# Pair products a step ahead, four products then three halvings on VectorE, and part of the first up product ahead of the logits

## The chip, the cores and the metric

One NeuronCore of a Trainium2 chip runs the whole program. The metric is the device time of one execution in microseconds (us). The engines are TensorE (PE in the rows, its weight loads PEld), VectorE (DVE), ScalarE (ACT), GpSimd (POOL) and SyncE (SP), which here only issues DMAs. They meet through semaphores that the program names itself.

## The reference

A block of two parts on 16 sequences of 128 x 256 in float32. `k` and `v` are the same tensor, so the outer products of a head's 8 rows are symmetric.

```python
x = x + xattn(ctx, ctx, layernorm(x), ssm_kernel, D, 8)
x = x + ffn(layernorm(x), w_gate, W1, b1, W2, b2)
# xattn, for each of 16 heads, 8 rows i, j and 256 positions:
kv  = einsum('bhil,bhjl->bijhl', k, v)
out = causal_conv(kv, ssm_kernel) + kv * D       # along the 256 positions
y   = einsum('bijhl,bhil->bjhl', out, q)
# ffn, 8 experts of 256 -> 128 -> 256, the two best of a softmax router:
h = gelu(x @ W1[e] + b1[e]);  out += combine[:, e] * (h @ W2[e] + b2[e])
```

## The kernel before

The 16 sequences are four groups (g = 0 to 3) of four. A group's attention has eight steps s of two heads each. For one step GpSimd and ScalarE form the pair products `kv` in a ring of four (`pairs`, the function with the line `kv<-kx`, and `square`). TensorE convolves them with Toeplitz matrices, head by head, into two banks `y_ps` (`convolve`). VectorE multiplies each head by q with two instructions (`times_q`: `z<-y_ps,qx`) and sums over the rows by halving `z`: `fold` k = 0 adds 32 + 32 columns (rows 128x512), k = 1 adds 16 + 16 (128x256). GpSimd makes the third halving (8 + 8, 128x128) and the last addition into `o_sb` (`folds`), then the pair products of a later step. After step 7, TensorE transposes `o_sb` (`attention_T`), VectorE adds it to x (`residual`) and takes the moments of the second norm (`norm2`), GpSimd takes rs and sh from them, ScalarE applies the norm (`normed`, xn2), TensorE transposes it, ScalarE copies it (`xh`, high part of the split float32) and VectorE subtracts (`lows`: `xl`, the low part).

From there the second half runs: 16 small matmuls for the logits (`logits`), the router on VectorE, a chain of 25 small instructions that wait for each other by the semaphore `route` (`router_max`, `router_top`, `router_combine`) with two exponentials on ScalarE between them, the up products (`up`, six matmuls for one expert, `m_ps`), the gelus (`hg`), the transposed combine weights (`combine_T`, `cT`), their spread over the experts (`spread`, `ob_ps`), the weighting (`weigh`: `hw<-hg,ob_ps`) and the down products. `up(e)` for e >= 2 waits until ScalarE has read the bank of e - 2, so `up(0, 2)` waits for `gelu(0, 0)`, and in ScalarE's queue that gelu stands behind the router's two exponentials.

Each engine has its program written out by hand in three parts: `opening()`, which holds group 0's attention and steps 0 to 5 of group 1 together with group 0's router and first experts, a loop of two iterations for groups 1 and 2 (each with the next group's attention in between), and the last group. The change is in the opening alone. There the weights are split too: `weight_low` exists on three engines. TensorE's and ScalarE's make `w1l`, the low part of W1, and GpSimd's makes `w2l`, the low part of W2, in four pieces of 128x512 with both operands in SBUF.

What holds a ring: `z` and `kv` have four slots. A pair product of step s waits for the convolution of step s - 4, a product by q of step s waits for `o_sb` of step s - 4, and the convolution of head h waits for the product by q of head h - 2.

Of the kernel before, what the change touches and what calls it, by code (L numbers as in the profile page):

```python
# [24 lines left out]
NC = L // P  # L25
# [5 lines left out]
HS = 2  # L31
# [11 lines left out]
def block_kernel(nc, x, k_src, toep_src, d_src, wgate, w1, b1t, w2, b2, out):  # L43
# [7 lines left out]
    with ctx:  # L51
# [235 lines left out]
        def _(pe):  # L287
# [43 lines left out]

            def combine_T(n):

                pe.wait_ge(route, (n + 1) * ROUTE)
                for t in range(GB):
                    last = nc.tensor.transpose(tr_ps[1][:, t * P:(t + 1) * P],
                                               comb2[:, t].rearrange("p a r -> p (a r)"), ident[:])
                last.then_inc(cT_ps, 1)
# [92 lines left out]
            def opening():  # L431

                pe.wait_ge(consts, 1)
                inputs_T(0)
                for s in range(6):
                    convolve(0, s, True)
                weight_low(0)
                convolve(0, 6, True)
                weight_low(1)
                convolve(0, 7, True)  # L440
                weight_low(2)
                inputs_T(1)
# [95 lines left out]
        def _(act):  # L538
# [70 lines left out]
            def opening():  # L609
# [20 lines left out]
                for j in range(3):  # L630
                    weight_low(j)
                    square(1, j)
                inputs(1, 0)
                inputs(1, 1)
                square(1, 3)
                weight_low(3)
                square(1, 4)
# [69 lines left out]
        def _(dve):  # L707
# [53 lines left out]
            def fold(g, s, k):  # L761
# [3 lines left out]
                else:  # L765
                    dve.wait_ge(fold1, g * STEPS + s + 1)
# [3 lines left out]
                                        ALU.add).then_inc((fold1, fold2)[k], 1)  # L770
# [137 lines left out]
            def opening():  # L908
# [9 lines left out]
                attend(0, 0)  # L918
                add_diagonal(3)
                for s in range(1, 6):  # L920
                    attend(0, s)
# [8 lines left out]
                attend(1, 1)  # L930
                attend(1, 2)
                lows(0)
                attend(1, 3)
# [3 lines left out]
                attend(1, 4)  # L937
                weigh(0, 0, first=True)
                attend(1, 5)
# [63 lines left out]
        def _(pool):  # L1003
# [24 lines left out]
            def folds(g, s):  # L1028
# [3 lines left out]
                pool.wait_ge(fold2, n)  # L1032
                nc.gpsimd.tensor_tensor(zz[:, :, 0:8], zz[:, :, 0:8], zz[:, :, 8:16], ALU.add).then_inc(fold3, 1)  # L1033
# [33 lines left out]
            def opening():  # L1067
# [28 lines left out]
                folds(0, 5)  # L1096
                folds(0, 6)
                folds(0, 7)
                pairs(1, 1)
                pairs(1, 2)  # L1100
# [74 lines left out]
```

## Time and profile before

| | |
|---|---|
| median of 3 runs | 215.36 us (215.35 to 216.15) |
| the profiled execution | 215.18 us, of which the span is 213.5 us |
| busy, share of the span | PE 92%, DVE 81%, POOL 54%, ACT 45% |
| mean granted clock of TensorE | 0.984 of full speed |

The span goes from the first to the last instruction. Matmul ends are modelled, so PE's share is not its share of peak. Times in the rows count from the start of the span. The opening lasts to about 61 us on TensorE and 65 us on VectorE, whose next 46 us are one iteration of the loop.

### The profile page before, as it was taken

The page shows a single profiled execution, that of the slowest core. Times are in us where ns is not written, and L with a number is a line of the kernel's source. Part 1 is how long each engine was busy: PE and PEld are TensorE (multiplying, and loading weights), DVE is VectorE, ACT ScalarE, POOL GpSimd, SP SyncE. Part 2 cuts the span into 40 slices and gives each one's busy share as a digit, 9 for nine tenths or more (in the row PEclk, how much of TensorE's full clock was granted, in tenths as well). Part 3 has the DMA queues.
Part 4 walks back from the last instruction along what each step waited for, and adds up shares of the span by engine and source line. Part 5 has one row for each costly group of instructions (what it writes and reads, how often), then busy time and mean ns, then how long its engine had stood idle before and what let it go on. Part 6 is the DMA issues. An engine that isn't in the chain of part 4 may idle for free.

```text
span 213.5 us, 3689 instructions
## 1 busy us (share of the span) xinstructions
PE 195.6 (92%) x1116; PEld 162.2 (76%) x1116; DVE 172.0 (81%) x468; ACT 96.0 (45%) x199; POOL 114.3 (54%) x147
## 2 busy tenths in 40 slices
PE   7878798788999799999998999999997898999995
PEld 7855466567877479898886688898885898988894
DVE  6799999899969999986789999958799863834721
ACT  2572555260645393803542774505534344447600
POOL 6886887786099797461155885560346520009000
PEclk9999999997899999999999999999999699999999
DMA  6999320020023000000420000001000000010011
GB/s 171 370 371 317 103 69 7 2 75 3 0 74 100 0 3 0 0 7 22 147 74 0 0 0 0 0 25 49 25 0 3 0 2 26 27 49 0 0 51 50
DMA packets 10014, 11.86 MB, mean 56 GB/s; under 512 B 1168, under 2 KB 8464, under 8 KB 10000
## 3 DMA queue, kind: packets, MB, share of 16 engines
q1 hardware_dynamic: 9728, 11.43, 16.9%
q10 hardware_dynamic: 272, 0.26, 0.4%
q8 instruction: 7, 0.11, 0.3%
q14 instruction: 7, 0.06, 0.1%
HBM read 9.59 MB, written 2.10 MB: 55 GB/s over the span
## 4 chain that ended last, share of the span: by engine, by line
PE 44%; DVE 35%; issue 10%; ACT 4%; POOL 3%; DMA 2%; DVEq 1%; ACTq 0%
DVE z L769 8%; PE m_ps L291 6%; DVE z L752 6%; PE m_ps L293 6%; PE m_ps L292 6%; PE y_ps L317 6%; DVE z L759 5%; DVE st L722 5%; ACT xn L563 4%; DVE hw L874 3%; PE y_ps L318 3%; PE ob_ps L348 2%; DVE x_sb L789 2%; DMA x_sb<-x 2%; PE tr_ps L412 2%
## 5 line engine op out<-in xcount | busy, mean ns | idle before, releaser
L317 PE MATMUL y_ps<-kv,toep 128*128 128x320 f32 x128 | 46.8, 447 | 5.1 <-DVE z L759 4.6
L769 DVE TENSOR_TENSOR z<-z 128x512 f32<-128x512 f32 x64 | 44.2, 696 | 0.1
L1033 POOL TENSOR_TENSOR z<-z 128x128 f32<-128x128 f32 x32 | 17.1, 533 | 47.5 <-DVE z L769 47.5
L1026 POOL TENSOR_TENSOR kv<-kx 128x512 f32<-128x512 f32 x32 | 34.5, 1082 | 0.0
L1044 POOL TENSOR_TENSOR hl<-hw,hh 128x512 fp32r<-128x512 f32 x16 | 21.9, 1386 | 19.7 <-ACT hh L590 19.7
L590 ACT CAST hh<-hw 128x512 fp32r<-128x512 f32 x32 | 19.5, 625 | 28.3 <-DVE hw L874 28.3
L752 DVE TENSOR_TENSOR z<-y_ps,qx 128x320 f32<-128x320 f32 x64 | 30.7, 480 | 1.7 <-PE y_ps L318 1.6
L318 PEld LDWEIGHTS y_ps<-kv,toep 128*128 128x128 f32 x128 | 24.3, 190 | 10.2
L874 DVE TENSOR_TENSOR hw<-hg,ob_ps 128x512 f32<-128x512 f32 x32 | 21.3, 681 | 11.5 <-PE ob_ps L348 9.4
L317 PEld LDWEIGHTS y_ps<-kv,toep 128*128 128x128 f32 x128 | 20.9, 189 | 10.5 <-issue 6.1
L318 PE MATMUL y_ps<-kv,toep 128*128 128x160 f32 x128 | 27.8, 299 | 0.0
L584 ACT ACTIVATE hg<-m_ps,b_sb 128x512 f32<-128x512 f32 x32 | 21.8, 694 | 13.2 <-PE m_ps L293 13.1
L291 PE MATMUL m_ps<-xh,w1h 128*128 128x512 f32 x64 | 26.7, 417 | 0.0
L293 PE MATMUL m_ps<-xh,w1l 128*128 128x512 f32 x64 | 25.7, 401 | 0.0
L292 PE MATMUL m_ps<-xl,w1h 128*128 128x512 f32 x64 | 25.6, 400 | 0.0
L759 DVE TENSOR_TENSOR z<-y_ps,qx 128x192 f32<-128x192 f32 x64 | 21.9, 343 | 0.0
L563 ACT ACTIVATE xn<-x_sb,sh,rs 128x256 f32<-128x256 f32 (+1 forms) x32 | 16.6, 590 | 10.3 <-POOL sh L1009 10.3
L1039 POOL TENSOR_TENSOR o_sb<-z 128x128 f32<-128x128 f32 x32 | 19.5, 610 | 2.7 <-POOL z L1033 0.3
L1007 POOL TENSOR_TENSOR rs<-mo,half 128x4 f32<-128x4 f32 x8 | 9.6, 1196 | 11.1 <-DVE mo L730 11.1
L348 PE MATMUL ob_ps<-cT,pickr 128*128 128x512 f32 x32 | 13.0, 448 | 2.3 <-DVE hw L874 2.3
L291 PE MATMUL m_ps<-w2h,hh 128*128 128x256 f32 x48 | 14.8, 308 | 0.0
L293 PEld LDWEIGHTS m_ps<-xh,w1l 128*128 128x128 f32 x64 | 12.4, 194 | 2.9
(133 smaller groups left out, 422.3 us busy)
## 6 DMA issues: line engine op xcount, KB each, us to landing
kx<-k SPq DMA_DIRECT2D x8, 384.0 KB, 3.2
toep<-ssm SPq DMA_DIRECT2D x4, 512.0 KB, 8.4
out<-x_sb SPq DMA_DIRECT2D x16, 128.0 KB, 1.7
x_sb<-x SPq DMA_DIRECT2D x3, 512.0 KB, 7.1
hw<-w SPq DMA_DIRECT2D x2, 512.0 KB, 12.3
pick<-w SPq DMA_DIRECT2D x1, 512.0 KB, 8.5
x_sb<-w SPq DMA_DIRECT2D x1, 512.0 KB, 5.6
x_sb<-x ACTq DMA_DIRECT2D x1, 256.0 KB, 3.2
```

The costliest lines, as they stand in the source:

```text
L291: nc.tensor.matmul(o, ah, bh, start=start, stop=False)
L292: nc.tensor.matmul(o, ah, bl, start=False, stop=False)
L293: return nc.tensor.matmul(o, al, bh, start=False, stop=stop)
L317: nc.tensor.matmul(yp[:, 0:2 * n], toep[:, h, 0:P], k, start=True, stop=False)
L318: nc.tensor.matmul(yp[:, n:2 * n], toep[:, h, P:2 * P], k[:, 0:n], start=False, stop=True).then_inc(y_ok, 1)
L563: nc.scalar.activation(dst[:, b, :], x_sb[:, batches(g, b, 1), :].rearrange("p b l -> p (b l)"), ACT.Identity, bias=sh[:, b:b + 1], scale= ...
L752: nc.vector.tensor_tensor(rows[:, :, 0:NPAIR].rearrange("p c (d i) -> p c d i", d=ND), yv, q_far, ALU.mult)
L759: nc.vector.tensor_tensor(mirror, yv[:, :, 1:ND - 1, :], q_near, ALU.mult).then_inc(z_ok, 1)
L769: nc.vector.tensor_tensor(zz[:, :, 0:n], zz[:, :, 0:n], zz[:, :, n:2 * n], ALU.add).then_inc((fold1, fold2)[k], 1)
L874: nc.vector.tensor_tensor(hw[:, e % RING, :], hg[:, e % RING, :], ob_ps[e % 2][:], ALU.mult).then_inc(hw_ok, 1)
L1026: nc.gpsimd.tensor_tensor(dst, near, far, ALU.mult).then_inc(kv_ok, 1)
L1044: nc.gpsimd.tensor_tensor(hl[:, e, :], hw[:, e % RING, :], hh[:, e, :].bitcast(F32), ALU.subtract).then_inc(hl_ok, 1)
```

## The change

VectorE: `attend_packed` takes the place of `attend` in the opening. A step is no longer product, halving, product, halving, but two heads' products (four instructions) and then the halvings: k = 0 of the step before, k = 2 of the step before that, k = 1 of the step before. The halving k = 2, 13 of them in the opening, moves from GpSimd to VectorE. GpSimd: pair products 4 of either group are formed ahead of the first `folds`, so each later one is a step further ahead. The last three pieces of `w2l` move from behind `pairs(1, 7)` to behind `pairs(1, 6)`, ahead of `folds(1, 2)`. TensorE: four of the six matmuls of the first up product (`up_high`, which need `xh` and the weights only) go ahead of the logits, two (`up_low`) behind them; the third and fourth piece of `w1l` move behind `attention_T`, with ScalarE's copies of them.

```diff
@@ TensorE
+            def up_high():
+                pe.wait_ge(wl_ok, CHUNKS)
+                pe.wait_ge(xh_ok, NC)
+                for c in range(NC):
+                    nc.tensor.matmul(m1_ps[0][:], w1h[:, c, 0, :], xh[:, c, :], start=c == 0, stop=False)
+                    nc.tensor.matmul(m1_ps[0][:], w1l[:, c, 0, :], xh[:, c, :], start=False, stop=False)
+            def up_low():
+                for c in range(NC):
+                    t = nc.tensor.matmul(m1_ps[0][:], w1h[:, c, 0, :], xl[:, c, :], start=False, stop=c == NC - 1)
+                t.then_inc(m1_ok, 1)
...
-                weight_low(2)
                 inputs_T(1)
                 convolve(1, 0)
                 attention_T(0, True)
+                weight_low(2)
+                convolve(1, 1)
                 weight_low(3)
-                convolve(1, 1)
...
+                up_high()
                 logits(0, range(GB))
-                pe.wait_ge(wl_ok, CHUNKS)
-                up(0, 0)
+                up_low()
                 up(0, 1)
@@ VectorE
+            def attend_packed(g, s):
+                for k in range(HS):
+                    times_q(g, s * HS + k)
+                if s:
+                    fold(g, s - 1, 0)
+                if s > 1:
+                    fold(g, s - 2, 2)
+                if s:
+                    fold(g, s - 1, 1)
...
-                attend(0, 6)
-                attend(0, 7)
-                attend_rest(0)
-                attend(1, 0)
+                attend_packed(0, 6)
+                attend_packed(0, 7)
+                fold(0, STEPS - 1, 0)
+                fold(0, STEPS - 2, 2)
+                fold(0, STEPS - 1, 1)
+                fold(0, STEPS - 1, 2)
+                attend_packed(1, 0)
...
-                attend(1, 5)
+                attend_packed(1, 5)
+                fold(1, 4, 2)
@@ GpSimd, folds
-                pool.wait_ge(fold2, n)
-                nc.gpsimd.tensor_tensor(zz[:, :, 0:8], zz[:, :, 0:8], zz[:, :, 8:16], ALU.add).then_inc(fold3, 1)
+                if not packed:
+                    pool.wait_ge(fold2, n)
+                    nc.gpsimd.tensor_tensor(zz[:, :, 0:8], zz[:, :, 0:8], zz[:, :, 8:16], ALU.add).then_inc(fold3, 1)
@@ GpSimd, opening
                 pairs(0, 2)
                 pairs(0, 3)
-                for s in range(4):
-                    folds(0, s)
-                    pairs(0, s + 4)
-                folds(0, 4)
+                pairs(0, 4)
+                for s in range(3):
+                    folds(0, s, True)
+                    pairs(0, s + 5)
+                folds(0, 3, True)
...
                 pairs(1, 3)
-                for s in range(4):
-                    folds(1, s)
-                    pairs(1, s + 4)
-                for j in range(1, CHUNKS):
-                    weight_low(j)
-                folds(1, 4)
+                pairs(1, 4)
+                for s in range(3):
+                    if s == 2:
+                        for j in range(1, CHUNKS):
+                            weight_low(j)
+                    folds(1, s, True)
+                    pairs(1, s + 5)
+                folds(1, 3, True)
+                folds(1, 4, True)
```

VectorE's program between the low part of group 0 (`xl`) and the first instruction of the router (`lg_sb`), step 3 of group 1. Before:

```order
L899 TENSOR_TENSOR xl<-tr_ps1,xh 128x512
L752 TENSOR_TENSOR z<-y_ps0,qx 128x8x40
L759 TENSOR_TENSOR z<-y_ps0,qx 128x8x3x8
L769 TENSOR_TENSOR z<-z 128x16x32
L752 TENSOR_TENSOR z<-y_ps1,qx 128x8x40
L759 TENSOR_TENSOR z<-y_ps1,qx 128x8x3x8
L769 TENSOR_TENSOR z<-z 128x16x16
L815 TENSOR_REDUCE lg_sb<-tr_ps1 128x32
```

The same place of the changed kernel:

```order
L926 TENSOR_TENSOR xl<-tr_ps1,xh 128x512
L768 TENSOR_TENSOR z<-y_ps0,qx 128x8x40
L775 TENSOR_TENSOR z<-y_ps0,qx 128x8x3x8
L768 TENSOR_TENSOR z<-y_ps1,qx 128x8x40
L775 TENSOR_TENSOR z<-y_ps1,qx 128x8x3x8
L785 TENSOR_TENSOR z<-z 128x16x32
L785 TENSOR_TENSOR z<-z 128x16x8
L785 TENSOR_TENSOR z<-z 128x16x16
L842 TENSOR_REDUCE lg_sb<-tr_ps1 128x32
```

The halvings now stand together, with the short one of GpSimd (128x16x8) between them, and all three are ahead of the router.

GpSimd's program from the second `o_sb` of group 1 to the end of the opening (`kv` pair products, `w2l` the low part of W2). Before:

```order
L1033 TENSOR_TENSOR z<-z 128x16x8
L1039 TENSOR_TENSOR o_sb<-z 128x2x8x8
L1026 TENSOR_TENSOR kv<-kx 128x16x32
L1051 TENSOR_TENSOR w2l<-pick,w2h 128x512
L1051 TENSOR_TENSOR w2l<-x_sb,w2h 128x512 x2
L1033 TENSOR_TENSOR z<-z 128x16x8
L1039 TENSOR_TENSOR o_sb<-z 128x2x8x8
```

The same stretch of the changed kernel:

```order
L1071 TENSOR_TENSOR o_sb<-z 128x2x8x8
L1057 TENSOR_TENSOR kv<-kx 128x16x32
L1083 TENSOR_TENSOR w2l<-pick,w2h 128x512
L1083 TENSOR_TENSOR w2l<-x_sb,w2h 128x512 x2
L1071 TENSOR_TENSOR o_sb<-z 128x2x8x8
L1057 TENSOR_TENSOR kv<-kx 128x16x32
L1071 TENSOR_TENSOR o_sb<-z 128x2x8x8 x2
```

In the first listing the row `kv<-kx` ahead of `w2l` is `pairs(1, 7)` and `folds(1, 3)` stands before it. In the second it is `pairs(1, 6)`, `folds(1, 1)` stands before it, and `folds(1, 2)` comes after `w2l`.

TensorE's program from the last convolution ahead of the logits (`y_ps1`) to the up products (`m1_ps`), of the changed kernel:

```order
L318 MATMUL y_ps1<-kv,toep 128x160
L337 MATMUL m1_ps0<-xh,w1h 128x512
L338 MATMUL m1_ps0<-xh,w1l 128x512
L423 MATMUL tr_ps1<-wgr,xh 128x16 x2
L426 MATMUL tr_ps1<-wgr,xl 128x8 x2
L343 MATMUL m1_ps0<-xl,w1h 128x512 x2
L291 MATMUL m1_ps1<-xh,w1h 128x512
```

Two of the four high matmuls and one of the four tiles of logits are listed. Before, all six matmuls into `m1_ps0` stood behind the logits.

## Rows read from the trace of the kernel before

**Rows 1.** The page: the span, and the chain that ended last, by engine.

```profile
span 213.5 us, 3689 instructions
...
PE 44%; DVE 35%; issue 10%; ACT 4%; POOL 3%; DMA 2%; DVEq 1%; ACTq 0%
```

**Rows 2.** The timeline of VectorE, group 0's steps: start, duration, engine, line, operation.

```profile
18.05 0.41 DVE L769 TENSOR_TENSOR z<-z 128x256 f32<-128x256 f32 x1
18.39 0.48 DVE L752 TENSOR_TENSOR z<-y_ps,qx 128x320 f32<-128x320 f32 x1
...
24.10 0.48 DVE L752 TENSOR_TENSOR z<-y_ps,qx 128x320 f32<-128x320 f32 x1
...
24.77 0.68 DVE L769 TENSOR_TENSOR z<-z 128x512 f32<-128x512 f32 x1
...
26.03 1.01 DVE L769 TENSOR_TENSOR z<-z 128x256 f32<-128x256 f32 x1
26.96 0.48 DVE L752 TENSOR_TENSOR z<-y_ps,qx 128x320 f32<-128x320 f32 x1
```

**Rows 3.** The timeline of GpSimd, the same steps.

```profile
14.43 2.49 POOL L1026 TENSOR_TENSOR kv<-kx 128x512 f32<-128x512 f32 x2
...
24.79 0.97 POOL L1039 TENSOR_TENSOR o_sb<-z 128x128 f32<-128x128 f32 x1
25.72 1.04 POOL L1026 TENSOR_TENSOR kv<-kx 128x512 f32<-128x512 f32 x1
```

**Rows 4.** The timeline of VectorE and GpSimd at the end of group 0.

```profile
34.54 1.61 DVE L769 TENSOR_TENSOR z<-z 128x256 f32<-128x256 f32 x3
...
36.96 0.46 POOL L1039 TENSOR_TENSOR o_sb<-z 128x128 f32<-128x128 f32 x1
...
38.16 1.28 DVE L789 TENSOR_TENSOR x_sb<-x_sb,tr_ps 128x512 f32<-128x512 f32 x2 [0.47 <-PE tr_ps L388]
```

**Rows 5.** The timeline of VectorE from the low part through the router.

```profile
47.34 1.28 DVE L899 TENSOR_TENSOR xl<-tr_ps,xh 128x512 fp32r<-128x512 f32 x2
...
50.95 0.21 DVE L815 TENSOR_REDUCE lg_sb<-tr_ps 128x32 f32<-128x64 f32 x1
...
52.32 0.91 DVE L834 SCALAR_TENSOR_TENSOR rest<-oh,lexp 128x32 f32<-128x32 f32 x1
...
53.86 0.16 DVE L841 TENSOR_TENSOR tdif<-raw,lrec 128x4 f32<-128x4 f32 x1
...
56.33 0.22 DVE L861 TENSOR_TENSOR comb<-comb,combh 128x64 f32<-128x64 f32 x1
```

**Rows 6.** One line of the source over the whole program: nanoseconds, min/median/max.

```profile
L834 DVE SCALAR_TENSOR_TENSOR rest<-oh,lexp x4: 191/192/911, 52.3 to 183.2; 128x32 f32<-128x32 f32 x4
```

**Rows 7.** The timeline of GpSimd, from the router to the end of the opening.

```profile
52.12 1.06 POOL L1026 TENSOR_TENSOR kv<-kx 128x512 f32<-128x512 f32 x1
...
60.84 1.27 POOL L1051 TENSOR_TENSOR w2l<-pick,w2h 128x512 fp32r<-128x512 f32 x1
62.06 3.20 POOL L1051 TENSOR_TENSOR w2l<-x_sb,w2h 128x512 fp32r<-128x512 f32 x2
```

**Rows 8.** The timeline of ScalarE: the first two gelus.

```profile
55.57 1.26 ACT L584 ACTIVATE hg<-m_ps,b_sb 128x512 f32<-128x512 f32 x2
```

**Rows 9.** The timeline of TensorE: `up(0, 2)` begins, and `convolve(1, 5)`.

```profile
56.47 0.50 PE L291 MATMUL m_ps<-xh,w1h 128*128 128x512 f32 x1
...
60.27 0.70 PE L317 MATMUL y_ps<-kv,toep 128*128 128x320 f32 x2
```

**Rows 10.** Stretch of TensorE: length, busy (instructions), granted clock, DMA share, GB/s.

```profile
50.70:55.00 4.30, 4.30 (x13) 0.60 0.01 4
```

**Rows 11.** The timeline of VectorE: a halving, the low part of b2, the loop's first product.

```profile
63.28 0.85 DVE L769 TENSOR_TENSOR z<-z 128x256 f32<-128x256 f32 x1
...
64.76 0.78 DVE L886 TENSOR_TENSOR b2r<-b_sb,b2r 32x256 fp32r<-32x256 f32 x1
65.57 0.49 DVE L752 TENSOR_TENSOR z<-y_ps,qx 128x320 f32<-128x320 f32 x1
```

More of the change, by code:

```diff
@@ L629, in opening @@
                 square(0, 7)
-                for j in range(3):
+                for j in range(2):
                     weight_low(j)
                     square(1, j)
+                square(1, 2)
                 inputs(1, 0)
@@ L635, in opening @@
                 square(1, 3)
+                weight_low(2)
+                square(1, 4)
                 weight_low(3)
-                square(1, 4)
                 square(1, 5)
@@ L765, in fold @@
                 else:
-                    dve.wait_ge(fold1, g * STEPS + s + 1)
+                    dve.wait_ge((fold1, fold2)[k - 1], g * STEPS + s + 1)
                 n = 32 >> k
@@ L769, in fold @@
                 nc.vector.tensor_tensor(zz[:, :, 0:n], zz[:, :, 0:n], zz[:, :, n:2 * n],
-                                        ALU.add).then_inc((fold1, fold2)[k], 1)
+                                        ALU.add).then_inc((fold1, fold2, fold3)[k], 1)
             def attend(g, s):
@@ L917, in opening @@
                 add_diagonal(2)
-                attend(0, 0)
+                attend_packed(0, 0)
                 add_diagonal(3)
                 for s in range(1, 6):
-                    attend(0, s)
+                    attend_packed(0, s)
                 weight_low(wgr[:, :, 1], wg_sb[:], wgr[:, :, 0], 1)
-                attend(0, 6)
-                attend(0, 7)
-                attend_rest(0)
-                attend(1, 0)
+                attend_packed(0, 6)
[5 more added lines that the diff above has]
+                attend_packed(1, 0)
                 residual(0)
@@ L929, in opening @@
                 norm2(0)
-                attend(1, 1)
-                attend(1, 2)
+                attend_packed(1, 1)
+                attend_packed(1, 2)
                 lows(0)
-                attend(1, 3)
+                attend_packed(1, 3)
                 router_max(0)
@@ L936, in opening @@
                 router_combine(0)
-                attend(1, 4)
+                attend_packed(1, 4)
                 weigh(0, 0, first=True)
-                attend(1, 5)
+                attend_packed(1, 5)
+                fold(1, 4, 2)
                 weigh(0, 1)
@@ L1026, in pairs, with folds @@
                 nc.gpsimd.tensor_tensor(dst, near, far, ALU.mult).then_inc(kv_ok, 1)
-            def folds(g, s):
+            def folds(g, s, packed=False):
                 zz = z[:, s % RING].rearrange("p h c w -> p (h c) w")
                 n = g * STEPS + s + 1
-                pool.wait_ge(fold2, n)
-                nc.gpsimd.tensor_tensor(zz[:, :, 0:8], zz[:, :, 0:8], zz[:, :, 8:16], ALU.add).then_inc(fold3, 1)
+                if not packed:
+                    pool.wait_ge(fold2, n)
+                    nc.gpsimd.tensor_tensor(zz[:, :, 0:8], zz[:, :, 0:8], zz[:, :, 8:16], ALU.add).then_inc(fold3, 1)
                 pool.wait_ge(fold3, n)
@@ L1090, in opening @@
                 pairs(0, 3)
-                for s in range(4):
-                    folds(0, s)
-                    pairs(0, s + 4)
-                folds(0, 4)
+                pairs(0, 4)
[3 more added lines that the diff above has]
+                folds(0, 3, True)
                 pairs(1, 0)
-                folds(0, 5)
-                folds(0, 6)
-                folds(0, 7)
+                folds(0, 4, True)
                 pairs(1, 1)
+                folds(0, 5, True)
+                folds(0, 6, True)
+                folds(0, 7, True)
                 pairs(1, 2)
```

## The prediction

> **What bounds the kernel now.** I read the page's chain first [rows 1]: 44% of the span lies on TensorE and 35% on VectorE, so either engine's delay reaches the end if it comes where that engine leads. In order of time the chain is on VectorE from the first steps to the low part at 47.3 us, then on TensorE (logits, up products, combine weights, `convolve(1, 5)`) until 61 us, then on VectorE again. The loop behind it is untouched, and TensorE has hardly any idle time in it. So the change is worth what it does to one moment: when VectorE enters the loop, 65.57 us now [rows 11]. What is gained or lost there is carried to the end.
>
> Then I read the steps of the opening on VectorE and GpSimd side by side. A head's two products take 0.67 us (24.10 to 24.77), the halving k = 0 takes 0.61 (0.68 less the 0.07 by which neighbours overlap, which 18.05 + 0.41 against 18.39 shows), and k = 1 takes 0.34 when free [rows 2]. The same k = 1 at 26.03 took 1.01 us. GpSimd's pair product ran from 25.72 to 26.76 [rows 3], and 26.76 + 0.34 is where the halving ended. The other way round, `o_sb` at 24.79 took 0.97 us against 0.46 in [rows 4], because VectorE's halving had begun at 24.77. A product by q, which reads PSUM, never shows this. So two-operand work from SBUF on VectorE and work of GpSimd take turns, and the later one waits for the whole of the other. The period of a step is 26.96 - 24.10 = 2.86 us for 2.29 us of work.
>
> **The packed steps.** A short halving k = 2 is not in the trace on VectorE. Twice the columns cost 0.27 more from k = 1 to k = 0, so half of k = 1's should cost 0.20; its bounds are 0 and 0.34. A packed step is then 2 x 0.67 + 0.61 + 0.20 + 0.34 = 2.49 us of work. GpSimd's own round is `o_sb` 0.45, pair product 1.0, and the wait for the three halvings 1.15, together 2.6, so the period becomes 2.6 and a step gains 0.26. Over steps 2 to 6 of group 0 that is 1.3 us. Against it:
> - Step 1 has a third pair product in its way. The two at 14.43 end at 16.92 [rows 3], the third at 17.9, and only then come the first two halvings, 0.95 us: step 2 begins at about 18.87 against 18.39 [rows 2]. Cost 0.5.
> - The low part of the gate weights, two operands from SBUF, stands right behind a block of halvings, when `o_sb` is waiting. Cost up to 0.45, which I take.
> - The tail. Now the halvings of step 7 follow each other from 34.54 [rows 4] and the last `o_sb` ends at 37.42. In the new order the block of step 7 ends at about 34.7, and behind it come `o_sb` 0.45, k = 0 0.61, k = 2 0.20, k = 1 0.34, `o_sb` 0.45, k = 2 0.20 and the last `o_sb` 0.5: 37.5. VectorE's own products of group 1 then end at 38.3, and the residual, at 38.16 now [rows 4], begins there.
>
> So the residual comes 0.15 us later, not earlier; bounds -0.7 (no wait at the gate weights, GpSimd never first in the tail) and +0.6. Two more short halvings lie between it and the router, 0.4 us, with two pair products in the way as now. The router, at 50.95 [rows 5], begins at about 51.5.
>
> **The router.** This is the term that decides. After the block of halvings of step 3 GpSimd may go on: `o_sb`, a pair product of 1.0 us and three pieces of `w2l`. One piece is 1.27 us (60.84); the two at 62.06 took 3.20 with halvings in their way [rows 7]. It waits for nothing else: weights and convolution are long there. Before, it had only the pair product at 52.12 and was then idle until VectorE left the router. And that one pair product held VectorE up: the instruction on `rest` asked at 52.32, ended at 53.23 and took 0.91 us [rows 5], just past 52.12 + 1.06. Its four executions take 0.191 except this one [rows 6]. Most of the router's instructions have two SBUF operands and wait for the one before, so GpSimd finds the gap to begin its next piece, and each piece holds the next of them. From 51.95 on: 1.0 + 3 x 1.27 + three turns of a small instruction, 0.45, end at 57.2. Where `rest` ended at 53.23, it now ends at 57.4. If the first of the four goes by while only reductions run, it is 0.6 less. I take 3.9 us for all that hangs on the router.
>
> What hangs on it: `tdif` at 53.86 [rows 5] frees the second exponential, behind it the gelu table and `gelu(0, 0)` at 55.57, of about 0.65 [rows 8]. `up(0, 2)` began at 56.47 [rows 9], 0.3 us behind that gelu. It now begins at 60.3 to 60.4, +3.9. The combine weights (last at 56.33 [rows 5]) are ready at about 60.4, inside `up(0, 2)`. TensorE meanwhile has done `up_low`, `up(0, 1)` and `convolve(1, 4)` by 54.5 and stands for almost 6 us. The matmuls moved ahead of the logits, some 0.9 us, buy nothing: they shorten a wait for the gelu, even in a kernel whose router is not held up.
>
> **The clock.** In the stretch from 50.70 to 55.00 TensorE was granted 0.60 of full speed, between its levels of 1.2 and 2.4 GHz, right behind the sparse logits [rows 10]: 0.4 x 4.30 = 1.7 us lost. After a wait of 6 us I expect such a spell in `up(0, 2)` and what follows. It costs between 0 and 1.7; I take 1.0, as part of it falls in waits. By the Trainium skill (TensorE: Matmul & The Clock Gate, "What's actually happening") the low level is the default, which activity releases, so the wait would bring the full spell and the sum would be 0.7 higher. The trace shows a spell behind sparse work, and no idle stretch that long.
>
> **Into the loop.** `convolve(1, 5)`, at 60.27 [rows 9], moves by 3.9 + 1.0 = 4.9 to 65.2. From there to the loop's first product it was 5.30 us. In that stretch `w2l` is gone: the halving at 63.28 falls from 0.85 to 0.41, the low part of b2 at 64.76 from 0.78 to about 0.4 [rows 11], together 0.8 less. Two short halvings and a wait for the second head, 0.5, come in. Net -0.35.
>
> Sum: 3.9 + 1.0 - 0.35 = **4.55 us**. The router's later start is inside the 3.9. On the profiled execution's 215.18 us that is 219.7. This execution stands 0.18 below the median of 215.36, so I keep **219.7**.
>
> **The rivals.**
> 1. *The router is not held up* (20%). For it: 25 short instructions might slip in, and a reduction or a reciprocal has one operand. Against it: [rows 6]. Then `rest` even loses its 0.72 of today, against a start 0.55 later. `up(0, 2)` hangs on `gelu(0, 0)` and gains 0.2, and the entry into the loop gains 0.35: 214.6, no difference. **Faster** it becomes if also the packed steps run at VectorE's own 2.49 (another 0.11 each, 0.5 in all): 214.1. This is the opposite sign. The point that decides is how many of the four GpSimd instructions catch a router instruction: each costs 1.0 to 1.3 us, so one already eats the gain, 215.7, and two lose 1.9, 217.1.
> 2. *Only one or two catch it* (13%), because a small instruction asks first or the router starts later than I think: 215.7 to 217.1.
> 3. *The spell of low clock lasts* until `convolve(1, 5)` and beyond, or the loop is entered with TensorE so late that it, not VectorE, leads: up to 1.5 to 2 us more, 221.5. This lies inside my main case (67%), whose own range is 217.8 to 221.8.
>
> Beside the first rival: the Trainium skill (SBUF — State Buffer, "Who interferes with whom") says that a VectorE instruction with two SBUF inputs and a GpSimd instruction that reads SBUF exclude each other and that the second fully blocks, while trn2's reductions never contend. By that rule size is no protection, and this change, which fills GpSimd's idle time beside the router, loses. The trace agrees in its one instance, 0.911 against 0.191 us.
>
> **The numbers.** A measurement of this kernel tells about 0.5%, 1.08 us, from no change. Slower by more: 67% plus the larger part of rival 2, 9%: 76%. Within: the rest of rival 2 and half of rival 1: 12%. Faster: 12%. The range runs from 214.5, which takes in half of rival 1, to 221.8, the upper end of the main case.
>
> **What would show it.** In the profile after: pair products, then three halvings, at a period near 2.6 us; the residual within 0.7 us of 38.2; three pieces of `w2l` while the router runs, and router instructions of 0.8 to 1.3 us among those of 0.2, about four of them; TensorE idle for 5 to 6 us ahead of `up(0, 2)`, then low clock; the loop entered by VectorE at about 70 us; an iteration of the loop as long as before. I am wrong if small instructions of the router keep their 0.2 us beside `w2l`, or if the loop swallows the delay, which would need idle time on both leading engines that the chain does not show.

## The result, and the profile after

The changed kernel takes **220.38 us** (median of 5 runs, 219.71 to 221.63) against 215.45 (5 runs, 215.35 to 218.15): ratio 1.020, 95% interval 1.016 to 1.024, so 4.9 us slower. The profiled execution took 221.63 us, 1.25 above its median, with a span of 219.9 us against 213.5 before and a mean granted clock of 0.977. So the moments below come from the slowest of the five runs after, and their shifts add up to 6.4 us and not to 4.9. Executions of one kernel differ by up to 3.6 us here, often but not always with the mean granted clock (216.34 us at 0.992 and 215.13 at 0.984 are both of the kernel before), so times are compared by medians and the profiles are read for places.

| moment, us | before | after | shift | forecast shift |
|---|---|---|---|---|
| step 2 of group 0 begins, VectorE | 18.39 | 19.02 | +0.63 | +0.5 |
| residual | 38.16 | 37.33 | -0.83 | +0.15 |
| low part `xl` | 47.34 | 47.55 | +0.21 | |
| router begins | 50.95 | 51.21 | +0.26 | +0.55 |
| `rest` ended | 53.23 | 56.32 | +3.09 | +4.2 |
| `up(0, 2)` | 56.47 | 59.41 | +2.94 | +3.9 |
| `convolve(1, 5)` | 60.27 | 65.92 | +5.65 | +4.9 |
| VectorE enters the loop | 65.57 | 71.92 | +6.35 | +4.55 |
| from there to the end of the span | 147.93 | 147.98 | +0.05 | 0 |

All of the loss is made between 50 and 72 us, and the loop gives nothing of it back. The chain has the shares it had, 42% on TensorE and 35% on VectorE, against 44% and 35% in [rows 1].

```profile
span 219.9 us, 3690 instructions
PE 42%; DVE 35%; issue 8%; ACT 8%; POOL 4%; DMA 2%; DVEq 1%; ACTq 0%; POOLq 0%
```

VectorE in group 0, which answers to [rows 2, 4]: the period of a packed step is 26.41 - 23.95 = 2.46 us. The seven halvings behind the last step took 2.81 together, and the residual comes 0.83 earlier than before.

```profile
23.95 0.48 DVE L768 TENSOR_TENSOR z<-y_ps,qx 128x320 f32<-128x320 f32 x1
...
25.28 1.22 DVE L785 TENSOR_TENSOR z<-z 128x512 f32<-128x512 f32 x3
26.41 0.48 DVE L768 TENSOR_TENSOR z<-y_ps,qx 128x320 f32<-128x320 f32 x1
...
33.04 2.81 DVE L785 TENSOR_TENSOR z<-z 128x512 f32<-128x512 f32 x7
...
37.33 1.28 DVE L816 TENSOR_TENSOR x_sb<-x_sb,tr_ps 128x512 f32<-128x512 f32 x2
```

Behind the residual, two halvings of group 1 (0.61 + 0.34 us when free) take 2.34 us beside two pair products of GpSimd:

```profile
42.82 2.34 DVE L785 TENSOR_TENSOR z<-z 128x512 f32<-128x512 f32 x2
```

```profile
42.40 2.48 POOL L1057 TENSOR_TENSOR kv<-kx 128x512 f32<-128x512 f32 x2
```

TensorE at the end of group 0 waits 2.02 us for `o_sb` (0.57 before, when a piece of `w1l` stood ahead of `attention_T`) and is then granted 0.67 of its speed from 36.60 to 41.70. The second row of the second fence belongs to the stretch from `up(0, 2)` on. Its columns are length, busy time with instructions, granted clock, DMA share and GB/s.

```profile
36.64 1.09 PE L402 MATMUL tr_ps<-ident,o_sb 128*128 128x128 f32 x8 [2.02 <-POOL o_sb L1071]
...
59.41 0.79 PE L291 MATMUL m_ps<-xh,w1h 128*128 128x512 f32 x1 [5.02 <-ACT hg L598]
...
65.92 0.70 PE L317 MATMUL y_ps<-kv,toep 128*128 128x320 f32 x2
```

```profile
36.60:41.70 5.10, 5.06 (x18) 0.67 0.00 2
59.30:65.40 6.10, 5.99 (x16) 0.51 0.07 7
```

The router on VectorE, and GpSimd beside it; these answer to [rows 5 to 7].

```profile
51.21 0.21 DVE L842 TENSOR_REDUCE lg_sb<-tr_ps 128x32 f32<-128x64 f32 x1
...
51.67 0.98 DVE L844 TENSOR_TENSOR lsub<-lg_sb,lmax 128x32 f32<-128x32 f32 x1
52.69 1.19 DVE L856 SCALAR_TENSOR_TENSOR eqr<-lsub,rank_sb 128x32 f32<-128x32 f32 x1
53.91 0.18 DVE L857 TENSOR_REDUCE first<-eqr 128x4 f32<-128x32 f32 x1
54.13 0.97 DVE L853 TENSOR_TENSOR oh<-rank_sb,first 128x32 f32<-128x32 f32 x1
55.14 1.18 DVE L861 SCALAR_TENSOR_TENSOR rest<-oh,lexp 128x32 f32<-128x32 f32 x1
...
56.95 0.16 DVE L868 TENSOR_TENSOR tdif<-raw,lrec 128x4 f32<-128x4 f32 x1
```

```profile
51.57 1.03 POOL L1057 TENSOR_TENSOR kv<-kx 128x512 f32<-128x512 f32 x1
52.57 1.26 POOL L1083 TENSOR_TENSOR w2l<-pick,w2h 128x512 fp32r<-128x512 f32 x1
53.79 2.48 POOL L1083 TENSOR_TENSOR w2l<-x_sb,w2h 128x512 fp32r<-128x512 f32 x2
```

Read the two side by side. Four VectorE instructions of 0.19 us take 0.98, 1.19, 0.97 and 1.18, and the first, second and fourth end within 0.06 us of the end of a GpSimd instruction (52.60, 53.83, 56.27). Four GpSimd instructions, four held. The reduction at 53.91 takes 0.18 beside a piece of `w2l`. By the Trainium skill (SBUF — State Buffer, "Who interferes with whom") a VectorE instruction with two SBUF inputs contends with a GpSimd instruction that reads SBUF, while on trn2 reductions never do; the rows agree, 0.97 to 1.19 against 0.18.

The end of the opening, which answers to [rows 11]. The low part of b2, 0.78 us before, stands 1.18 us: the loop's first pair product on GpSimd runs from 70.58 to 71.62 beside it.

```profile
68.41 1.68 DVE L785 TENSOR_TENSOR z<-z 128x512 f32<-128x512 f32 x4
...
70.71 1.18 DVE L913 TENSOR_TENSOR b2r<-b_sb,b2r 32x256 fp32r<-32x256 f32 x1
71.92 0.49 DVE L768 TENSOR_TENSOR z<-y_ps,qx 128x320 f32<-128x320 f32 x1
```

```profile
70.58 1.04 POOL L1057 TENSOR_TENSOR kv<-kx 128x512 f32<-128x512 f32 x1
```

### The profile page after: what moved, and what is told of

Its sections match the earlier page's. It is cut to its first block, busy times and chain, and to the rows that moved or that the text cites. A ratio compares the mean times of both kernels' runs of the same rounds, so it can differ in the third digit from the quotient of the medians.

```text
span 219.9 us, 3690 instructions
## 1 busy us (share of the span) xinstructions
PE 196.5 (89%) x1116; PEld 162.6 (74%) x1116; DVE 176.2 (80%) x481; ACT 95.8 (44%) x199; POOL 106.3 (48%) x134
## 4 chain that ended last, share of the span: by engine, by line
PE 42%; DVE 35%; issue 8%; ACT 8%; POOL 4%; DMA 2%; DVEq 1%; ACTq 0%; POOLq 0%
DVE z L785 8%; PE m_ps L291 6%; PE y_ps L317 6%; DVE z L768 6%; PE m_ps L292 6%; PE m_ps L293 6%; DVE z L775 4%; ACT xn L577 4%; DVE st L738 4%; DVE hw L901 3%; PE y_ps L318 3%; PE ob_ps L362 2%; POOL o_sb L1071 2%; DMA x_sb<-x 2%; PE ob_ps L291 1%
## 5 line engine op out<-in xcount | busy, mean ns | idle before, releaser
L785 DVE TENSOR_TENSOR z<-z 128x256 f32<-128x256 f32 (+2 forms) x77 | 43.6, 592 | 0.2
L1057 POOL TENSOR_TENSOR kv<-kx 128x512 f32<-128x512 f32 x32 | 33.9, 1066 | 0.0
L318 PEld LDWEIGHTS y_ps<-kv,toep 128*128 128x128 f32 x128 | 24.6, 192 | 10.5 <-issue 0.6
L1071 POOL TENSOR_TENSOR o_sb<-z 128x128 f32<-128x128 f32 x32 | 18.6, 585 | 26.0 <-DVE z L785 24.4
L291 PE MATMUL m_ps<-xh,w1h 128*128 128x512 f32 x62 | 26.2, 422 | 5.0 <-ACT hg L598 5.0
L1065 POOL TENSOR_TENSOR z<-z 128x128 f32<-128x128 f32 x19 | 10.6, 556 | 36.9 <-DVE z L785 36.9
L317 PEld LDWEIGHTS y_ps<-kv,toep 128*128 128x128 f32 x128 | 21.7, 194 | 8.6 <-issue 5.8
L293 PE MATMUL m_ps<-xh,w1l 128*128 128x512 f32 x62 | 25.1, 405 | 0.0
L291 PEld LDWEIGHTS m_ps<-xh,w1h 128*128 128x128 f32 x62 | 12.2, 197 | 7.5 <-ACT hg L598 5.7
L291 PE MATMUL ob_ps<-w2h,hh 128*128 128x256 f32 x48 | 14.1, 293 | 1.2 <-DVE hw L901 1.1
```

Of the source, the lines that this page charges most:

```text
L291: nc.tensor.matmul(o, ah, bh, start=start, stop=False)
L293: return nc.tensor.matmul(o, al, bh, start=False, stop=stop)
L317: nc.tensor.matmul(yp[:, 0:2 * n], toep[:, h, 0:P], k, start=True, stop=False)
L318: nc.tensor.matmul(yp[:, n:2 * n], toep[:, h, P:2 * P], k[:, 0:n], start=False, stop=True).then_inc(y_ok, 1)
L785: nc.vector.tensor_tensor(zz[:, :, 0:n], zz[:, :, 0:n], zz[:, :, n:2 * n], ALU.add).then_inc((fold1, fold2, fold3)[k], 1)
L1057: nc.gpsimd.tensor_tensor(dst, near, far, ALU.mult).then_inc(kv_ok, 1)
```

## The experiments

Ratios are to runs of the kernel before on the same chip. In the diffs + and - stand against the kernel that is named. The moment at which VectorE enters the loop is called the entry below.

**w2l moved back (e1).** The theory is that `w2l` beside the router makes the loss. The three pieces go behind `folds(1, 3)`, all else as after.

```diff
                     if s == 2:
-                        for j in range(1, CHUNKS):
+                        for j in range(1, 1):
                             weight_low(j)
                     folds(1, s, True)
                     pairs(1, s + 5)
                 folds(1, 3, True)
+                for j in range(1, CHUNKS):
+                    weight_low(j)
                 folds(1, 4, True)
```

> The changed kernel with the last three pieces of w2l behind pairs(1, 7) and folds(1, 3) again, where the kernel before has them; all else as changed. Theory (GpSimd's pieces hold the router up): one of the four long router instructions is left, held by the pair product; tdif moves from 56.95 us to about 53.5, up(0, 2) from 59.4 to about 56, no wait of 5 us on TensorE and so little low clock there: 214 to 216 us. Rival (the packed steps or the reordered up product cost the time): it stays within 1 us of the changed kernel's 220.4.

Measured 219.13 us, ratio 1.0147 [1.0119, 1.0175]. Of the router the expectation held: only one instruction is held there (0.98), `rest` takes 0.19, `tdif` comes at 53.80 and `up(0, 2)` at 56.26, as early as before. Of the time it missed. In the new order `folds(1, 3)` has to wait for VectorE's halvings of step 5, so `w2l` came 5 us later than in [rows 7] and lay beside the first instructions of the loop:

```profile
65.08 0.57 POOL L1071 TENSOR_TENSOR o_sb<-z 128x128 f32<-128x128 f32 x1 [4.82 <-DVE z L785]
65.61 1.32 POOL L1083 TENSOR_TENSOR w2l<-pick,w2h 128x512 fp32r<-128x512 f32 x1
66.89 3.16 POOL L1083 TENSOR_TENSOR w2l<-x_sb,w2h 128x512 fp32r<-128x512 f32 x2
```

From the entry (67.24) to the end of the span it is 150.06 us here, 2.1 more than in after. Most of this lies ahead of the loop's first residual, which comes 14.05 us behind the entry against 12.62. So `w2l` costs there too. The clock was low too, 0.70 from 37 to 42 us and 0.76 from 54 to 60. So this placement is no clean undoing; e5 comes nearer to one.

**w2l alone (e2).** Before, with only the pieces moved to behind `pairs(1, 6)`.

```diff
-                for s in range(4):
+                for s in range(3):
                     folds(1, s)
                     pairs(1, s + 4)
-                for j in range(1, CHUNKS):
-                    weight_low(j)
+                    if s == 2:
+                        for j in range(1, CHUNKS):
+                            weight_low(j)
+                folds(1, 3)
+                pairs(1, 7)
                 folds(1, 4)
```

> The kernel before with one part of the change: the three pieces of w2l behind pairs(1, 6) instead of pairs(1, 7). Theory: three router instructions behind the one on rest are held, about 1.2 us each; tdif comes some 2.4 us later, the combine weights 3.5 us later; less is in VectorE's way behind the router: 217 to 219.5 us. Rival (the move of w2l is free where VectorE's instructions are small): within 0.5% of 215.45 us.

Measured 216.70, ratio 1.0053 [1.003, 1.0076], just under what was expected. Each piece does hold a router instruction, `tdif` among them (the pair product holds `rest`, the three pieces hold the three long ones below it):

```profile
52.27 0.92 DVE L834 SCALAR_TENSOR_TENSOR rest<-oh,lexp 128x32 f32<-128x32 f32 x1
...
53.62 0.78 DVE L840 TENSOR_TENSOR raw<-second,lrec 128x4 f32<-128x4 f32 x1
54.43 1.21 DVE L841 TENSOR_TENSOR tdif<-raw,lrec 128x4 f32<-128x4 f32 x1
55.56 0.18 DVE L843 TENSOR_TENSOR eq<-rest,second 128x32 f32<-128x32 f32 x1
55.78 1.14 DVE L844 TENSOR_TENSOR eqr<-eq,rank_sb 128x32 f32<-128x32 f32 x1
```

But the pieces start later against the router, 1.73 us behind its first small instruction (53.10 - 51.37) where after has 0.90 (52.57 - 51.67), and the last hold falls behind `tdif`, where only the combine weights hang on it. `gelu(0, 0)` came 1.6 us late (57.19 against [rows 8]) and the loop was entered 0.93 late. The clock was full from 54 us on; the spell behind the logits was there as in [rows 10], 0.65.

**One piece beside the router (e3).** After, with one piece left there and two behind `folds(1, 3)`.

```diff
-                        for j in range(1, CHUNKS):
+                        for j in range(1, 2):
                             weight_low(j)
...
                 folds(1, 3, True)
+                for j in range(2, CHUNKS):
+                    weight_low(j)
```

> The changed kernel with one piece of w2l ahead of folds(1, 2) and two behind pairs(1, 7) and folds(1, 3). Theory (every GpSimd instruction holds one router instruction for its own length): exactly two long router instructions instead of four; tdif at about 54.5 us, 2.4 us ahead of the changed kernel; time between e1 and the changed kernel, about 216 to 217.5 us. Rival (GpSimd's share of the time beside the router counts, not how often it meets it): nothing sharp about the number of long instructions.

Measured 218.66 (216.24 to 219.39), ratio 1.010 [1.0049, 1.0152]. The time missed: 216 to 217.5 was expected, and in the median it is not told apart from e1. The count is exact: two GpSimd instructions, two held, and `tdif` at 55.07, between 53.80 (e1) and 56.95 (after).

```profile
51.56 0.98 DVE L844 TENSOR_TENSOR lsub<-lg_sb,lmax 128x32 f32<-128x32 f32 x1
52.58 1.19 DVE L856 SCALAR_TENSOR_TENSOR eqr<-lsub,rank_sb 128x32 f32<-128x32 f32 x1
...
54.25 0.19 DVE L861 SCALAR_TENSOR_TENSOR rest<-oh,lexp 128x32 f32<-128x32 f32 x1
```

Two of its six executions took 216.2 and 216.4 us at a mean clock of 0.991, four 218.6 to 219.4 at 0.976. It is one program, and what the records show to differ is the clock granted: about 2.5 us between the two groups.

**Matmuls into the wait (e4).** After, with 22 matmuls whose result nobody reads while TensorE waits for the gelu.

```diff
                 convolve(1, 4)
+                for _ in range(22):
+                    nc.tensor.matmul(ob_ps[0][:], w1h[:, 0, 0, :], xh[:, 0, :], start=True, stop=True)
                 up(0, 2)
```

> The changed kernel with 22 more matmuls of 512 columns on TensorE behind convolve(1, 4), into a bank that nobody reads, about 4.8 us at full clock, which lie in the wait for gelu(0, 0). They compute nothing that is used. Theory (the wait costs twice, the second time by a spell of low clock in up(0, 2), combine_T and up(0, 3)): granted clock 1.0 from 59.4 us on and convolve(1, 5) 2.5 to 2.9 us earlier, 217.5 to 218 us. Rival (the clock spell has another cause, or the loop gives the time back): within 0.5% of the changed kernel.

Measured 218.87, ratio 1.0134 [1.0108, 1.0159]. Four router instructions are held as in after, and `up(0, 2)` starts at 59.30. From there the clock is full, and `convolve(1, 5)` comes 2.8 us sooner than in after:

```profile
53.99 5.28 PE L472 MATMUL ob_ps<-xh,w1h 128*128 128x512 f32 x22
...
63.09 0.70 PE L317 MATMUL y_ps<-kv,toep 128*128 128x320 f32 x2
```

```profile
54.00:66.00 12.00, 11.96 (x56) 1.00 0.13 39
```

In the median it is 1.5 us, less than the 2.4 to 2.9 that was expected; of the profile's 2.8 us, 0.6 are lost again behind the entry (148.59 us to the end against 147.98).

**w2l behind the router, not behind a fold (e5).** After, with the pieces right behind `pairs(1, 7)`, ahead of `folds(1, 3)`.

```diff
-                    if s == 2:
-                        for j in range(1, CHUNKS):
-                            weight_low(j)
                     folds(1, s, True)
                     pairs(1, s + 5)
+                for j in range(1, CHUNKS):
+                    weight_low(j)
                 folds(1, 3, True)
```

> The changed kernel with the three pieces of w2l directly behind pairs(1, 7), ahead of folds(1, 3), so neither beside the router nor, as in e1, behind an o_sb that waits for a later step. Theory A (what is left of the loss in e1 is partly where e1 put w2l, beside the last halvings of the opening and the first of the loop): router as in e1, the loop entered at about 66.5 us and the first residual of the loop 13.4 us behind the low part of b2, as before, not 14.9; 217 to 217.8 us. Theory B (e1's loss is the clock spell alone): as e1, 219.1 within 0.5%.

Measured 216.67 (12 runs), ratio 1.0041 [1.0015, 1.0066]. This undoes one line of the change: 220.38 becomes 216.67, a little better than expected, and 3.7 of the 4.9 us are gone (3.4 if the ratios to before are compared). Of the two theories on e1 the first holds: the clock was not all of its loss. `tdif` is at 52.96, `weigh(0, 0)` at 59.22. Part of the difference between the two profiles is older than `w2l`: after had the slow stretch behind `attention_T`, e5's profiled execution had not, and its router begins at 49.99 against 51.21. e6 below had it too, with the router at 51.38, and spans 215.8 us against 219.9 (with 8 matmuls in the later wait), so this stretch is not what makes the loss. What is left stands behind it: from `weigh(0, 0)` to the entry it is 7.15 us against 5.28 before, and from there to the end 148.53 against 147.93. GpSimd works on `w2l` from 59.38 to 63.58, and VectorE's four halvings, 1.68 us in after, take 2.85; the low part of b2 meets the loop's first pair product as in after.

```profile
61.69 2.85 DVE L785 TENSOR_TENSOR z<-z 128x512 f32<-128x512 f32 x4
64.45 0.67 DVE L901 TENSOR_TENSOR hw<-hg,ob_ps 128x512 f32<-128x512 f32 x1
65.16 1.18 DVE L913 TENSOR_TENSOR b2r<-b_sb,b2r 32x256 fp32r<-32x256 f32 x1
```

```profile
60.62 2.96 POOL L1083 TENSOR_TENSOR w2l<-x_sb,w2h 128x512 fp32r<-128x512 f32 x2
...
65.02 1.04 POOL L1057 TENSOR_TENSOR kv<-kx 128x512 f32<-128x512 f32 x1
```

**The same with matmuls in the waits (e6, e7).** e6 is e5 with 8 such matmuls ahead of `up(0, 2)`; e7 has 8 more ahead of `attention_T(0)`.

```diff
                 convolve(1, 4)
+                for _ in range(8):
+                    nc.tensor.matmul(ob_ps[0][:], w1h[:, 0, 0, :], xh[:, 0, :], start=True, stop=True)
                 up(0, 2)
...
                 convolve(1, 0)
+                for _ in range(8):
+                    nc.tensor.matmul(ob_ps[0][:], w1h[:, 0, 0, :], chunks(w1h)[:, 0], start=True, stop=True)
                 attention_T(0, True)
```

> e5 with 8 more matmuls of 512 columns behind convolve(1, 4), into a bank that nobody reads, in the wait for gelu(0, 0) of about 2 us. Theory (the low clock behind that wait puts convolve(1, 5) 1.5 us late): granted clock 1.0 from 54 to 62 us, convolve(1, 5) at about 60.1 us, 1.2 to 1.5 us less than e5. Rival (the spell only moves on, or the time is given back in the loop): e5 within 0.5 us.

> e6 with 8 such matmuls also in the wait of 2 us ahead of attention_T. Theory (the low clock behind that wait holds up w1l, behind which ScalarE's normed stands, and eats the 0.8 us that the packed steps gained by the residual): xn starts 0.6 us earlier than in e6 and the router as much, the time 0.5 to 0.8 us less than e6 and at or under the kernel before, 214.8 to 215.8 us. Rival: the halvings and pair products on VectorE's side set the router's start, no gain over e6.

Measured 216.86, 1.004 [1.0016, 1.0064], and 216.77, 1.004 [1.0015, 1.0066]: no gain over e5, both expectations missed. In e7's profile the clock was 1.00 in both stretches, in e6's 0.66 from 37 to 42 us, where it has no matmuls to fill the wait. That stretch shows in the work behind it: `normed` began at 44.09 in e6 and at 42.72 in e7, the entry moved from 67.76 to 66.83 and the span from 215.8 to 215.0. But e6's profiled execution was 0.7 us above its median. In e5's the clock had been full without any of these matmuls (`normed` at 42.24), and the mean clocks of its twelve executions, 0.983 to 0.992, are those of e6 and e7. So there was, as far as the mean clock tells, little low clock in e5 for them to take away.

**The packed steps alone (e8).** e5 with TensorE and ScalarE as before: `w1l` pieces in the old order and `up(0, 0)` whole, behind the logits.

```diff
...
-                up_high()
                 logits(0, range(GB))
-                up_low()
+                pe.wait_ge(wl_ok, CHUNKS)
+                up(0, 0)
                 up(0, 1)
```

> The kernel before with the packed steps and the earlier pair products alone: w1l, the first up product and w2l stand where the kernel before has them (w2l ahead of folds(1, 3)). Theory: the residual 0.8 us earlier than before at 37.3; half of that is left at the router; up(0, 0) whole behind the logits keeps TensorE busy up to gelu(0, 0), so the low clock behind a wait does not come on the path: 214.5 to 215.8 us. Rival (packing itself costs, by more halvings on VectorE): 216 to 217 us.

Measured 216.73, ratio 1.0031 [1.0007, 1.0055], which is the rival's range. `w2l` stands ahead of `folds(1, 3)` here as in e5; in the kernel before it stands behind it. The split of `up(0, 0)` and the order of `w1l` are worth 0.06 us (e5 against e8), which no measurement here can tell from nothing. And packing without them is no gain, though its profile has the residual at 37.40 against 38.16. Its four halvings at the end take 2.50 us and the low part of b2 1.18, so from `weigh(0, 0)` to the entry it is 6.82 us, as in e5 far above the 5.28 of before.

**w2l spread out (e9).** After, with the pieces where GpSimd was idle: one behind `weight_low(0)`, one behind `pairs(1, 5)`, one behind `pairs(1, 7)`.

```diff
                 weight_low(0)
+                weight_low(1)
                 rstd_2(0)
...
-                    if s == 2:
-                        for j in range(1, CHUNKS):
-                            weight_low(j)
                     folds(1, s, True)
                     pairs(1, s + 5)
+                    if s == 0:
+                        weight_low(2)
+                weight_low(3)
                 folds(1, 3, True)
```

> The changed kernel with the three pieces of w2l each in another idle stretch of GpSimd: behind the first piece (39 us), behind pairs(1, 5) (49 us), behind pairs(1, 7) (59 us). Theory (what e5 still loses, it loses where w2l, o_sb and the loop's first pair product meet the four halvings and the low part of b2 at the end of the opening): the four halvings of step 5 take 1.7 us and not 2.85, the loop is entered about 1 us earlier than in e5 against weigh(0, 0), 215.4 to 216 us, no longer slower than before. Rival (the packed order needs its waits back in the loop whatever GpSimd does): as e5, 216.7 us within 0.3%.

Measured 217.25, ratio 1.0063 [1.0047, 1.0079]: a miss, and inside what the rival gave. The halvings at the end fall from 2.85 to 1.68 and `weigh(0, 0)` to `weigh(0, 1)` from 5.23 to 4.06 us, as expected. The clock goes with the missing gain: 0.69 from 37 to 42 us, 0.76 from 54 to 60, which e5's profiled execution did not have, and five of its six executions had a mean clock of 0.976, where none of e5's was under 0.983. Why these executions had it and those of e5 had not, no run shows.

**The low part of b2 earlier (e10), and matmuls with it (e11).** e10 is e9 with that instruction ahead of `weigh(0, 0)`, where VectorE waits; e11 adds e7's two groups of 8 matmuls.

```diff
                 attend_packed(1, 4)
+                weight_low(b2r[QR:2 * QR], b2_sb[QR:2 * QR], b2r[QR:2 * QR], PARTS)
                 weigh(0, 0, first=True)
                 attend_packed(1, 5)
                 fold(1, 4, 2)
                 weigh(0, 1)
-                weight_low(b2r[QR:2 * QR], b2_sb[QR:2 * QR], b2r[QR:2 * QR], PARTS)
```

> e9 with VectorE's low part of b2 ahead of weigh(0, 0), where VectorE waits 1.1 us for TensorE, instead of at the end of the opening, where it meets the loop's first pair product. Theory: it takes 0.4 us there in a wait, and its 1.18 us go at the entry into the loop, though the first halving of the loop may wait for the same pair product instead: 0.4 to 1.2 us less than e9, 214.4 to 215.4 us. Rival: the pair product holds the next halving by as much, no gain.

> e10 with the idle-filling matmuls of e7 (8 ahead of attention_T, 8 ahead of up(0, 2)). Theory (clock spells behind the two waits of 2 us, in some executions only): the slower of e10's executions go, median 0 to 0.6 us less. Rival: no difference, since e6 and e7 showed none against e5.

e10 measured 216.30 (213.91 to 217.48), ratio 0.9991 [0.9957, 1.0024], 0.95 us below e9 as expected, though the time itself is above the 214.4 to 215.4 that stood there. **e11 measured 214.89 us** (214.20 to 215.77), ratio 0.9955 [0.9937, 0.9973], 0.45% below before and some 2.4% below after, where at most 0.6 us under e10 was expected and 1.4 came. Their clocks in the two stretches, e10 and then e11:

```profile
37.00:42.00 5.00, 5.00 (x18) 0.66 0.01 2
54.00:60.00 6.00, 3.77 (x15) 0.79 0.00 0
```

```profile
37.00:42.00 5.00, 4.79 (x22) 1.00 0.01 2
54.00:60.00 6.00, 5.61 (x27) 1.00 0.00 0
```

And VectorE in e11, where the loop is entered at 64.40 against 65.57 in [rows 11], 4.67 us behind `weigh(0, 0)` (7.15 in e5). Of this, 0.3 us is given back behind the entry, as the rival had it: the loop's first residual comes 12.95 us behind it in e10 and e11, 12.62 in e9.

```profile
58.64 0.57 DVE L917 TENSOR_TENSOR b2r<-b_sb,b2r 32x256 fp32r<-32x256 f32 x1
...
62.20 1.68 DVE L789 TENSOR_TENSOR z<-z 128x512 f32<-128x512 f32 x4
...
64.40 0.48 DVE L772 TENSOR_TENSOR z<-y_ps,qx 128x320 f32<-128x320 f32 x1
```

e7 had the same matmuls without the spread and the b2 move: 216.77. These two moves are worth 1.9 us once the clock is full, and the matmuls 1.4 us (e10 to e11) once the moves are made. The matmuls alone gave nothing on e5, and the spread alone (e9) nothing; the b2 move was not run alone.

**The same moves in the kernel before (e12).** Before, with the pieces spread and b2 moved as in e10, unpacked.

> The kernel before, not packed, with w2l spread as in e9 (39 us, behind pairs(1, 5), behind pairs(1, 7)) and b2's low part as in e10. Theory (packing is worth the 0.8 us that it gains at the residual and keeps): this gains at the entry into the loop as e10 does, but stays 0.5 to 0.8 us above e10. Rival (packing is worth nothing): equal to e10 or below it.

Measured 217.80 (216.70 to 219.53), ratio 1.0072 [1.005, 1.0095]. This is further above e10 than the 0.5 to 0.8 us that was expected. Its profiled execution is its slowest, so it says little of its median. One row of it names a cost: a small instruction of `norm2` stands 0.97 us beside two pieces of `w2l`.

```profile
42.18 0.97 DVE L724 TENSOR_TENSOR mo<-st 128x4 f32<-128x4 f32 x1
```

```profile
40.63 2.51 POOL L1051 TENSOR_TENSOR w2l<-pick,w2h 128x512 fp32r<-128x512 f32 x2
```

In the packed kernel (e9) the same two pieces end at 37.37 + 2.49 = 39.86, ahead of `norm2`'s small instructions, which take 0.17 from 40.50 on. So with the moves the packed kernel is 1.5 us below the unpacked one (216.30 against 217.80), while packing alone (e8) and the moves alone (e12) are both slower than before. How much of the 1.5 us is packing and how much this meeting of `w2l` with `norm2` is not shown.

## Why the prediction was right, and where it was off

The direction, the place and the time (220.38 against 219.7, range 214.5 to 221.8) came out. That the two times lie 0.7 us apart is in part luck. The sum gave 4.55 us on the profiled execution, and profile against profile it was 6.4: the hold was priced 1.0 too high, the clock 1.7 and the entry 1.05 too low. The median lies nearer to 219.7 because the profiled execution after was the slowest. Two slips of the working are small: 0.5 less 0.8 is -0.3 and not -0.35, and the chances of no difference and of faster add up from the rivals to 14% and 10%, not to 12% each.

- **Packed step.** Period 2.46 for 2.6 forecast. Three halvings take 1.22 - 0.07 = 1.15 us, so k = 2 is 0.20, as estimated, and VectorE runs at its own pace there: GpSimd's next `o_sb` is recorded from 26.24 us on, just ahead of the end of the block at 26.50, so it is VectorE that is served first. Where GpSimd had work waiting, it did get between the halvings (2.34 us for two, at 42.82). Step 2's start was +0.63 for +0.5.
- **Residual.** Mis-sized: -0.83 where +0.15 was forecast, even beyond the bound of -0.7. The cause: the tail was priced with a turn of GpSimd between the halvings, and seven halvings took 2.81, some 0.3 more than their free sum of 2.5.
- **Up to the router.** +0.26 for +0.55, though the residual was early. Not foreseen: the move of `w1l` behind `attention_T` left TensorE a wait of 2.02 us (0.57 before, 0.94 in e8, which has the old order), behind this wait TensorE ran at 0.67, the `w1l` pieces ended later, and ScalarE's `normed`, queued behind its copy of one, began at 43.94 against 43.31 before. e6 and e7 show it, which differ only in the matmuls ahead of `attention_T(0)`: `normed` at 44.09 with the clock at 0.66, at 42.72 with it full.
- **The router.** Right in kind and count: four held, and e3 makes it two with two instructions. Mis-sized in the turns, 0.45 us, which cost nothing because GpSimd's instructions follow each other without a gap. The hold was 2.94 on `up(0, 2)` for 3.9. Its price in the median is 3.7 us (after against e5), the clock included, and net of what `w2l` costs at its new place in e5.
- **The clock.** Mis-sized: 5.65 - 2.94 = 2.7 us for 1.0, above its bound of 1.7. The bound came from a spell of 4.3 us, and this one lasted 6.1 at 0.51, 0.49 x 6.1 = 3.0 us. e4 takes it away: `convolve(1, 5)` comes 3.79 us behind `up(0, 2)`, as before (3.80), and not 6.51; the median falls by 1.5. By the Trainium skill (TensorE: Matmul & The Clock Gate, "HAM oscillation — how this bites in real kernels") a wait between bursts of matmuls can bring the clock down, and the next burst then starts slow. The rows agree, 0.51 behind 5.02 us idle. The rule that the prediction set beside its sum, the full spell and 0.7 more, was nearer to the 2.7.
- **Into the loop.** Mis-sized and of the wrong sign: +0.70 for -0.35. `w2l` was gone as foreseen, but the low part of b2 met the loop's first pair product (1.18 for 0.4), and the four halvings took 1.68, some 0.3 more than their free sum of 1.35.
- **The matmuls ahead of the logits** buy nothing: held as far as it can be told, 0.06 us between e5 and e8, where the order of `w1l` differs too.
- **The loop** neither gave back nor took: held for this change, 147.98 us against 147.93. The other packed kernels take 0.1 to 0.7 us more behind the entry, and e1 2.1, so it is not untouched by what GpSimd still has to do there.

The first rival, that short instructions slip in, is refuted by 0.98, 1.19, 0.97 and 1.18. But its other half, that with a free router the change would be no slower, is not borne out either: e5 and e8 free it and stay 0.3 to 0.4% above before. Their profiles put this behind `weigh(0, 0)`: in e5, at full clock, that instruction comes 1.07 us earlier than before and the entry 0.80 later. The four halvings beside `w2l` (2.85) and the low part of b2 beside the pair product (1.18) stand there, and with both moved, in e11, the entry comes 1.17 earlier than before. How the 0.3 to 0.4% divides between these, the 0.6 us behind the entry and the clock stays **open**; e8's one profile is its slowest execution, with the clock at 0.59 from 48 to 54 us.

## What to carry to other kernels

Before filling GpSimd's idle time, look at what VectorE does there: a chain of small two-operand instructions that wait for each other pays the whole length of each GpSimd instruction, one for one. Count the GpSimd instructions beside such a chain and multiply by their length. Then look at the place that the work leaves or moves to: `w2l` cost something beside the halvings (e5), beside the loop's start (e1) and beside the small instructions of `norm2` (e12) too. And price a new wait of TensorE with the slow stretch behind it: an earlier spell of 4.3 us was no bound for the one of 6.1 us that came.

## What the runs showed of the hardware

- A GpSimd instruction of 1.03 us made a 0.19 us VectorE instruction take 0.98, one of 1.26 made it 1.19; a reduction beside it took 0.18. In four routers, each pair product and each piece of `w2l` held one instruction of the chain (4 of 4 in after and in e2, 2 of 2 in e3, 1 of 1 in e1).
- Three halvings in a row kept their 1.22 us while GpSimd waited for them. With GpSimd's work ready they did not: two took 2.34 us beside pair products, four took 2.85 beside `w2l` (e5) and 1.68 without it (e9).
- A wait of 2.0 us ahead of `attention_T` was followed by a stretch at 0.66 to 0.70 in the profiled executions of after, e1, e3, e4, e6, e9 and e10, though not in that of e5, whose program is the same up to there, and in neither where matmuls filled it (e7, e11: 1.00). Behind waits of 0.57 and 0.94 us at this place the clock was 1.00 (before, e8). One kernel's executions fell in two groups by the clock, at 216.3 and 218.8 us (e3).
- Matmuls of which nobody reads the result are worth 1.4 to 1.5 us in two kernels (e4, e11) and nothing in a third (e6, e7), whose executions had little low clock to begin with.
